# Slot-to-expert table computed on 96 partitions and turned by a transfer, and a bias wait moved behind the first gather of the second layer

**Trace summary.** How to read it: one execution, slowest core, us unless ns; L and a number is a source line. 1 busy time by engine, 2 the same in 40 slices (tenths; PEclk the granted TensorE clock), 3 DMA queues, 4 the chain that set the end, 5 groups by cost and what they waited for, 6 DMA issues and landing times. The chain is left out here.

```text
span 1928.7 us, 41802 instructions
## 1 busy us (share of the span) xinstructions
PE 1789.2 (93%) x11920; PEld 1328.8 (69%) x11920; DVE 1367.3 (71%) x3354; ACT 989.7 (51%) x1887; POOL 653.2 (34%) x825
## 2 busy tenths in 40 slices
PE   3999999999999999977999959999999999999997
PEld 2566665655665655546899947777777777777775
DVE  6888888888888888747734436666666666666665
ACT  1555555555555555535534425555555555555552
POOL 2222222222222222215766623333333333333311
PEclk9999999999999999979999979999999999999998
DMA  2561222122222122204623210000000000000000
GB/s 88 147 199 55 65 65 65 60 63 65 65 65 64 60 63 66 100 1 143 207 83 92 82 57 6 12 11 11 11 11 11 11 11 11 11 11 11 11 6 11
DMA packets 106335, 105.52 MB, mean 55 GB/s; under 512 B 13576, under 2 KB 76424, under 8 KB 106024
## 3 DMA queue, kind: packets, MB, share of 16 engines
q1 hardware_dynamic: 102184, 96.44, 16.7%
q0 software_dynamic: 4096, 8.40, 1.3%
HBM read 58.58 MB, written 46.14 MB: 54 GB/s over the span
## 5 line engine op out<-in xcount | busy, mean ns | idle before, releaser
L523 ACT ACTIVATE probs<-ps_b 128x512 f32<-128x512 f32 (+1 forms) x704 | 364.1, 561 | 347.0 <-PE ps_b L336 339.0
L639 DVE TENSOR_REDUCE neg_part<-ps_a 128x4 f32<-128x512 f32 x640 | 407.6, 684 | 29.4 <-PE ps_a L315 27.7
L778 POOL TENSOR_SCALAR_AFFINE_SELECT probs<-probs 128x512 f32<-128x512 f32 x256 | 163.8, 640 | 564.0 <-ACT probs L523 564.0
L315 PE MATMUL ps_a<-k_z,q_pk 128*128 128x512 f32 x640 | 314.1, 493 | 10.4 <-DVE neg_part L639 10.4
L336 PE MATMUL ps_b<-q_max,k_z 128*128 128x512 f32 (+3 forms) x1024 | 287.3, 336 | 6.4 <-ACT probs L523 5.8
L336 PEld LDWEIGHTS ps_b<-q_max,k_z 128*128 128x128 f32 x1024 | 182.7, 189 | 72.3 <-ACT probs L523 51.3
L352 PE MATMUL ps_o<-probs,v_pk 128*32 128x512 f32 (+3 forms) x2048 | 191.8, 447 | 0.0
L315 PEld LDWEIGHTS ps_a<-k_z,q_pk 128*128 128x128 f32 x640 | 123.0, 192 | 52.1 <-DVE neg_part L639 33.9
L1541 PE MATMUL ps<-xn,phi_k 128*128 128x130 f32 x1024 | 118.5, 276 | 0.0
L1541 PEld LDWEIGHTS ps<-xn,phi_k 128*128 128x128 f32 x1024 | 116.0, 191 | 0.1
L1398 POOL TENSOR_TENSOR qn_lo<-phi_q,qn_hi 128x512 fp32r<-128x512 f32 x64 | 93.8, 1476 | 61.6 <-ACT qn_hi L1641 60.4
(11 more groups left out here) (290 smaller groups left out, 3964.4 us busy)
## 6 DMA issues: line engine op xcount, KB each, us to landing
k_z<-k_scratch SPq DMA_DIRECT2D x256, 48.0 KB
q_pk<-q_scratch SPq DMA_DIRECT2D x256, 48.0 KB
k_scratch<-kq_hi SPq DMA_DIRECT2D x32, 256.0 KB, 2.9
q_scratch<-kq_hi SPq DMA_DIRECT2D x32, 256.0 KB, 3.1
x_sorted<-zeros SPq DMA_DIRECT2D x12, 512.0 KB, 4.7
x_in<-x_sorted SPq DMA_DIRECT2D x24, 256.0 KB, 2.8
y_sorted<-y_go SPq DMA_DIRECT2D x24, 256.0 KB, 2.4
k_scratch<-kq_lo SPq DMA_DIRECT2D x16, 256.0 KB, 2.9
```

The lines of the kernel that those rows point to most:

```text
L315: pe.matmul(bank, q_pk[:, ga, s * P:(s + 1) * P], k_z[:, ga, :, kb * P:(kb + 1) * P], start=kb > s, stop=True, skip_group_check=True).then ...
L523: act.activation(probs[:, s % 2, h0:h0 + heads, 0:n], ps_b[score_bank(B_BANKS, UNITS, g, u)][:, 0:heads * n].rearrange("p (h c) -> p h c", ...
L639: dve.tensor_reduce(neg_part[:, ga % 2, s, :, kb], ps_a[score_bank(A_BANKS, BLOCKS, ga, k)][:].rearrange("p (h c) -> p h c", h=GH), AX.X, ...
L778: pool.affine_select(out=diag, in_=diag, compare_op=ALU.is_ge, fill=0.0, base=0, pattern=[[0, GH], [-1, P]], channel_multiplier=1).then_in ...
```

**Starting point.**

| what | value |
|---|---|
| median of 3 runs | 1930.32 us (1928.18 to 1931.31) |
| profiled execution's own time | 1930.41 us |
| its span in the profile | 1928.7 us |
| busy share of the span: PE, PEld, DVE, ACT, POOL | 93%, 69%, 71%, 51%, 34% |
| shared stage of layer 0's experts | about 871 to 965 us of the span |
| slot stage | about 965 to 1110 us |
| layer 1 | from about 1113 us |

**Task.**

```python
x = x + _L0_attn_ref(_layernorm(x), ...)
x = x + _L0_ffn_ref(_layernorm(x), ...)      # top-1 of 32 experts, plus a shared expert
x = x + _L1_attn_ref(_layernorm(x), ...)     # linear attention, then + b_out
x = x + _L1_ffn_ref(_layernorm(x), ...)

def _L0_ffn_ref(x, ...):
    shared_out = _swiglu(x, shared_gate_w, shared_up_w, shared_down_w)
    topk_ids = argmax(x @ gate_w)
    xs = x * sigmoid(topk_val)
    order = argsort(topk_ids)                # rows sorted by expert
    g = grouped_mm(xs[order], routed_gate_w, tokens_per_expert)
    u = grouped_mm(xs[order], routed_up_w, tokens_per_expert)
    d = grouped_mm(silu(g) * u, routed_down_w, tokens_per_expert)
    return shared_out + d[argsort(order)]
```

**Modification.** The table is no longer computed on every partition along the free axis. `iota_q` becomes one column with the partition's own number, so partition q compares the 32 ends with q, and three VectorE instructions, once, after batch 0, give slot q's expert in `slot_col`. SyncE then moves the 96 numbers of that column into row 0 of `slot_expert` with one transfer, ahead of batch 1's weights. In layer 1, GpSimd's wait for the bias moves from ahead of the first gather to the place where the bias is first added.

```diff
-        passes = sb("passes", [P, SLOTS // 2, E0])
-        passed = sb("passed", [P, SLOTS])
+        passes = sb("passes", [P, E0])
+        passed = sb("passed", [P, 1])
+        slot_col = sb("slot_col", [P, 1], I32)
...
                 b = 2 * i + par
+                if isinstance(b, int) and b == 1:
+                    sp.wait_ge(s_slot, 3)
+                    sp.dma_start(slot_expert[0:1, :].unsqueeze(2), slot_col[0:SLOTS, :]).then_inc(s_slot, 16)
...
-            def tile_experts(half):
-                q = slice(half * SLOTS // 2, (half + 1) * SLOTS // 2)
-                wide = [P, SLOTS // 2, E0]
-                if half:
-                    dve.wait_ge(s_slot, 4)
-                dve.tensor_tensor(passes[:], slots_end[:].unsqueeze(1).broadcast_to(wide),
-                                  iota_q[:, q].unsqueeze(2).broadcast_to(wide), ALU.is_le).then_inc(s_slot, 1)
-                dve.wait_ge(s_slot, 4 * half + 1)
-                dve.tensor_reduce(passed[:, q], passes[:], AX.X, ALU.add).then_inc(s_slot, 1)
-                dve.wait_ge(s_slot, 4 * half + 2)
-                dve.tensor_scalar(passed[:, q], passed[:, q], float(E0 - 1), None, ALU.min).then_inc(s_slot, 1)
-                dve.wait_ge(s_slot, 4 * half + 3)
-                dve.tensor_copy(slot_expert[:, q], passed[:, q]).then_inc(s_slot, 1)
+            def tile_experts():
+                dve.tensor_scalar(passes[:], slots_end[:], iota_q[:, 0:1], None, ALU.is_le).then_inc(s_slot, 1)
+                dve.wait_ge(s_slot, 1)
+                dve.tensor_reduce(passed[:], passes[:], AX.X, ALU.add).then_inc(s_slot, 1)
+                dve.wait_ge(s_slot, 2)
+                dve.tensor_scalar(slot_col[:], passed[:], float(E0 - 1), None, ALU.min).then_inc(s_slot, 1)
...
-                if isinstance(b, int) and 0 <= b < 2:
-                    tile_experts(b)
+                if isinstance(b, int) and b == 0:
+                    tile_experts()
...
-            pool.wait_ge(s_slot, 8)
+            pool.wait_ge(s_slot, 3 + 16)
...
                 if exists(nxt):
                     wait(pool, s_xn3, nxt, 1, 1, NB)
+                    if isinstance(b, int) and b == -1:
+                        pool.wait_ge(s_wb, 16)
                     x_n = x_res[:, ds(nxt * NT, NT), :]
...
             pool.wait_ge(s_set, 4)
-            pool.wait_ge(s_wb, 16)
             turns(pool, body, lambda: pool.wait_ge(s_w, W_ALL))
...
-        "iota_e": rep(np.arange(E0, dtype=f)), "iota_q": rep(np.arange(SLOTS, dtype=f)),
+        "iota_e": rep(np.arange(E0, dtype=f)), "iota_q": np.arange(P, dtype=f)[:, None],
...
-               "iota_q": sb("iota_q", [P, SLOTS]),
+               "iota_q": sb("iota_q", [P, 1]),
```

**After the run.** About level: a run takes 0.34% less time than it did.

| | before | after |
|---|---|---|
| median | 1930.32 us (7 runs, 1924.78 to 1932.65) | 1921.97 us (7 runs, 1918.09 to 1925.67) |
| ratio | | 0.9966, 95% interval 0.9953 to 0.9979 |
| span of the profiled execution | 1928.7 us | 1921.8 us |

The change makes the kernel faster by 0.21 to 0.47%. The two medians differ by 8.35 us, the ratio gives 6.6 us.

What follows compares the result with a forecast made beforehand. GpSimd's scatters were taken to bound the shared stage, with TensorE needing nearly the same per batch. 4.4 us there plus 0.7 us from layer 1's first gather, summed to 5.1 us, gave 1925.2 us, range 1922.6 to 1928.2.

Steps and rivals of the forecast that it cites:

- GpSimd's pace is the limit, so what it loses is not made up: Shared stage: 64 nearly back-to-back scatters, about 5.05 us a batch, set its end; it and the slot stage start 4.36 us earlier.
- 0.73 + 1.14 us for two stretched scatters and 2.49 us for the idle time: Shared stage: GpSimd's losses from two scatters during VectorE's wide comparison and from later waiting for ScalarE's rows, all recovered.
- The first gather starts up to 0.9 us earlier; I count 0.7 us: Layer 1: without the bias wait GpSimd's first gather starts earlier, and the first sum, which waits for it, gains 0.7 us.
- this doubt: Layer 1: the first gather may be held by weight transfers; this or another cause of the scatter losses leaves only 3 us.
- The strongest way to the other side: Shared stage: column or shifted transfers slow scatters and TensorE restarts longer at its lower clock, giving 1934 us; slower: chance 0.04.

**Why the prediction was nearly right, and where it was not.**

The prediction was 1925.2 us (range 1922.6 to 1928.2): 4.4 us from the shared stage, in which layer 0's rows are scattered, and 0.7 us from layer 1's first gather. The direction and the place of the main gain held; the 0.7 us did not come, and the 4.4 us were right in size but put down to the wrong parts. The level missed because the kernel before had been measured high: from its later median of 1926.44 us the same sum of 5.1 us gives 1921.3 us.

**The cause of the gain.** The old table kept VectorE busy for two blocks of about 4 us, after batches 0 and 1. VectorE's next low half came late by that, TensorE and ScalarE with it, and GpSimd had no scaled rows to scatter. (A batch's low half is the part of its rows that VectorE makes and without which TensorE can't multiply; TensorE waited 1.70 and 2.39 us for two of them before and not at all after.) GpSimd's 64 scatters need 1.26 us each and set the length of the stage, so its lost time is never made up. From first to last scatter the kernel before took 85.32 us and the kernel after 80.76: 4.56 us. With two blocks of reductions of nearly the same length put back beside the new table, TensorE waited 1.59 and 2.10 us again, the stretch was 84.90 us, and the time (1926.45 us) that of the kernel before (1926.44 us): holding VectorE is the cause, and reductions do it as well as the table did. The 4.56 us are good to about 1.5 us: with the new table the stretch was 80.73, 80.76, 80.93 and, in a trace in which TensorE's clock stayed low for longer at its start, 82.26 us.

**"GpSimd's pace is the limit, so what it loses is not made up": right.** It says that whatever GpSimd loses between its scatters moves the end of the stage. The estimate was 4.36 us and 4.56 came. After the change every scatter starts 0.30 us behind the last, but for the first of batch 1.

**"0.73 + 1.14 us for two stretched scatters and 2.49 us for the idle time": right as a sum, wrong as causes.** It adds up three losses of GpSimd: two scatters of 1.69 and 2.10 us where 0.96 is usual, and later an idle time of 2.79 us where 0.30 is usual. The scatters of 1.69 and 2.10 us were stretched by the wide comparison: with two such comparisons put back alone, scatters of 1.69 and 1.47 us ended 0.83 and 0.84 us after the comparison, just as the 0.83 us in both cases before. But in the kernel before they cost next to nothing of their own. GpSimd's scatter at 903.02 us started when ScalarE's rows were there, and shorter scatters would only have made the idle time ahead of it 1.87 us longer. The run with two blocks of reductions shows it: no stretched scatter, idle times of 1.63 and 2.34 us above the usual, and nearly the whole cost. Adding up all that GpSimd loses gives the right total where one cause stands behind it; removing the stretch alone would not have gained its share. The reverse does not hold: with the two comparisons alone, each less than half as long as an old block, one trace took 4.33 us more than the kernel after, 1.39 us of that by a fall of TensorE's clock. The page "SBUF — State Buffer" of the Trainium skill (section "Who interferes with whom") states that a VectorE instruction with two SBUF inputs contends with a GpSimd instruction that reads SBUF. The trace agrees: the comparison has two such inputs, and of the scatters only those that began while one ran are over 1.05 us, the first of the stage (1.22 us) aside; beside the reductions, with one input, they take at most 1.02 us.

**"The first gather starts up to 0.9 us earlier; I count 0.7 us": wrong, it is nothing.** GpSimd did start 0.80 us sooner after the last memset (0.25 us instead of 1.05), but the first sum started 10.20 us after it instead of 10.17. With the wait put back the sum came even earlier, 9.14 us after the memset, in a landing that varies by about 1 us from trace to trace. With all of layer 1's weight transfers held back until the gather had landed it came after 7.78 us. So the transfers beside the gather set its end. The prediction named this doubt and then gave it too little weight: it read the wait that ended GpSimd's idle time and not the one that ended VectorE's, 3.3 us after the last gather had left GpSimd.

**The time.** 1921.97 us lies 0.6 us below the range, and the measured difference of 8.35 us is more than the traces can place in the changed code. The 1930.32 us for the kernel before were high: it had 1926.44 us over 31 later runs, and whether that is chance or the occasion no run shows. Beside those 31 runs the change with the bias wait put back took 1922.38 us and the change with `iota_q` as wide as before 1922.48 us, 4.1 and 4.0 us less; their ratios of 0.9985 and 0.9977 and that of the change itself, 0.9966, have 4.56 us (0.9976) inside each interval. Of the 6.9 us between the two profiled spans 2.28 us arose before the first scatter, where TensorE's clock fell to half at the end of attention before and not after (rows below). That does not belong to the old table: traces of three kernels with the new one have such falls too, at 0.50 between 832 and 838 us. The strongest way to the other side, new hand-overs that slow scatters or cost clock, did not happen: the scatters took 0.96 us, the one transfer of the column took SyncE 0.62 us, and TensorE was granted its full clock from 878 us to the last scatter.

The end of attention in the kernel before, then one of the same two stretches in the kernel after; the columns are the stretch, its length, the busy times of TensorE's matmuls and weight loads, VectorE, ScalarE and GpSimd, the granted clock as a share of 2.4 GHz, and the transfers' busy share and GB/s:

```profile
824.00:826.00 2.00, 1.72 (x6) 0.68 (x10) 0.82 (x4) 1.59 (x4) 1.14 (x2) 0.63 0.00 0
826.00:828.00 2.00, 2.00 (x12) 0.85 (x4) 0.68 (x4) 0.00 (x0) 0.73 (x1) 0.52 0.00 0
```

```profile
826.00:828.00 2.00, 2.00 (x21) 1.24 (x18) 0.93 (x3) 1.09 (x2) 0.64 (x2) 1.00 0.00 0
```

**What to carry to other kernels.**

Before adding up an engine's losses, ask which of them end at the same later wait: those are one loss, and the chain that ends the wait is the one to change (here VectorE's two blocks, 4.1 us by themselves). A small table that is the same on every partition can be computed across partitions and turned by one transfer (0.64 us of VectorE instead of about 8), as long as nobody needs it at once. Taking a wait away from in front of a gather gained nothing here, where other transfers set when the gather landed; holding those back made the first sum start 2.4 us earlier.

**What the runs showed of the hardware.**

**A cast that waits or not at the start, worth 4 us.** All seven traces fall into two kinds at their very beginning, whatever the change. A cast of VectorE meets GpSimd's memsets. From the timeline of the kernel after, and of the one with the bias wait put back:

```profile
8.68 7.73 DVE L744 CAST ident_r<-ident 128x128 fp32r<-128x128 f32 x1 [0.42 <-DMA before<-in_before]
...
8.80 0.53 POOL L802 MEMSET q_pk<- 128x512 f32 x1
...
9.26 1.94 POOL L801 MEMSET k_z<- 128x512 f32 x4
```

```profile
8.71 0.24 DVE L744 CAST ident_r<-ident 128x128 fp32r<-128x128 f32 x1 [0.44 <-DMA before<-in_before]
...
8.80 0.61 POOL L802 MEMSET q_pk<- 128x512 f32 x1
```

The same cast takes 7.73 or 0.24 us. In three traces (before, after, reductions) it took 6.97 to 7.73 us and attention's first maximum (`q_max`) came at 51.9 to 52.0 us; in the other four 0.24 to 0.41 us and 47.8 to 47.9 us. That is 4.1 us of the 10 us by which the runs of one kernel differ. Since before and after are of the same kind, it explains nothing of their two spans. What decides the kind is not shown: the cast starts at 8.68 us in the one trace and at 8.71 us in the other. The page "SBUF — State Buffer" of the Trainium skill (section "Who interferes with whom") has a cast in VectorE's two-port mode and GpSimd shut each other out for a whole instruction. The trace agrees in kind and not in length: the cast waits through a train of memsets of about 0.5 us each and ends when the train does. No run here took the memsets away.

**The landing of a gather beside other transfers.** The last of the four indirect gathers was waited for until 2.15 to 4.21 us after its end on GpSimd in the six traces with the weight transfers beside it and 1.67 us in the one without them.

**A short wait can cost clock, or not.** TensorE waited 2.39 us for a low half in the kernel before and was granted its full clock from 896 to 900 us; with the comparisons alone it waited 2.23 us and was granted 0.50 from 896 to 898 us. What decides it is open, and a fall costs what its stretch loses: 4.27 us instead of 2.88 us for the same products.
